# One transfer for adjacency, identity and columns; diagonal blocks kept and restored on chip; norm factors scaled in pairs

## The diff under test

The transposed adjacency, the identity and the column vectors become one array, `front`, filled by one transfer; X of both own graphs comes in one transfer ahead of it, and the later graphs come in pairs. ScalarE copies the four raw diagonal blocks aside before the identity is added and back after graph 3 has been normalized, in place of the second fetch; SyncE waits for nothing before the later transfers. The rows are summed in one reduction. One operation of GpSimd scales both factors of a norm by the degree factor, after both have been made. Graph 0 is normalized and split in two halves of two tiles. The statistics of graph 1 move ahead of the adjacency, those of graph 3 behind the first aggregate. TensorE's warming products change from 12 and 6 to 14 and 8, and the second set moves ahead of the wait for the degree factor.

```diff
...
 BLOCKS = {}
-for _name, _n in (("ident", 1), ("L0_W1", 2), ("L0_W2", 2),
+for _name, _n in (("L0_W1", 2), ("L0_W2", 2),
                   ("L1_Wg0", 1), ("L1_Wg1", 1), ("L1_Wih", 16), ("L1_Whh", 16),
...
 NBLOCKS = sum(n for _, n in BLOCKS.values())
-EARLY_BLOCKS = 5
+EARLY_BLOCKS = 4
...
-X_LOADS = [(b,) for b in range(OWN)] + [(b, b + 1) for b in range(OWN, GRAPHS, 2)]
+X_LOADS = [(b, b + 1) for b in range(0, GRAPHS, 2)]
...
         W = sb("W", [P, NBLOCKS, P])
-        COL = sb("COL", [P, NCOLS])
+        front = sb("front", [P, NT * NODES + P + NCOLS])
+        adjT = front[:, 0:NT * NODES].rearrange("p (t n) -> p t n", t=NT)
+        ident = front[:, NT * NODES:NT * NODES + P]
+        COL = front[:, NT * NODES + P:]
         ROW = sb("ROW", [P, len(ROWS), D])
...
         X = sb("X", [P, OWN, NT, D])
-        adjT = sb("adjT", [P, NT, NODES])
         adjN = sb("adjN", [P, NT, NODES])
...
-        adj_in, w_ident, w_early, w_late, vec_in, row_in = (
-            sem(n) for n in ("adj_in", "w_ident", "w_early", "w_late", "vec_in", "row_in"))
-        adjT_in = [sem(f"adjT_in{m}") for m in range(NT)]
+        adj_in, front_in, w_early, w_late, row_in = (
+            sem(n) for n in ("adj_in", "front_in", "w_early", "w_late", "row_in"))
+        diag_kept, diag_raw = sem("diag_kept"), sem("diag_raw")
         x_in = [sem(f"x_in{j}") for j in range(len(X_LOADS))]
...
-        def pool_scales(pool, j):
+        def pool_bias(pool, j):
             pool.wait_ge(ln_rstd, j + 1)
-            if j < LN_L1:
-                graphs = len(X_GROUPS[j])
-                scale = ln_of(RSTD, j).rearrange("p (b t) -> p b t", b=graphs)
-                g.tensor_tensor(scale, scale, dinv.unsqueeze(1).to_broadcast([P, graphs, NT]), ALU.mult).then_inc(ln_scale, 1)
-                pool.wait_ge(ln_scale, j + 1)
-            g.tensor_tensor(ln_of(NBIAS, j), ln_of(NMEAN, j), ln_of(RSTD, j), ALU.mult).then_inc(ln_bias, 1)
+            g.tensor_tensor(ln_of(NBIAS, j), ln_of(NMEAN, j), ln_of(RSTD, j), ALU.mult).then_inc(ln_scale if j < LN_L1 else ln_bias, 1)
+
+        def pool_degrees(pool, j):
+
+            pool.wait_ge(ln_scale, j + 1)
+            at, graphs = LN_AT[j], len(X_GROUPS[j])
+            for b in range(graphs):
+                both = AFFINE[:, :, at + NT * b:at + NT * (b + 1)]
+                last = g.tensor_tensor(both, both, dinv.unsqueeze(1).to_broadcast([P, 2, NT]), ALU.mult)
+            last.then_inc(ln_bias, 1)
...
             pool_power(pool, j)
-            pool_scales(pool, j)
+            pool_bias(pool, j)
+            if j < LN_L1:
+                pool_degrees(pool, j)
...
                     last.then_inc(own_norm, 1)
+                if j == 0 and i == 1:
+                    last.then_inc(norm_ok, 1)
             return last
-        def over_nodes_split(ps, high, low, start=True, stop=True, pe=None, parts=0):
+        def kept(b):
+
+            return b + 2
+
+        def over_nodes_split(ps, high, low, start=True, stop=True, pe=None, parts=0, low_ok=own_lo):
...
-                    pe.wait_ge(own_lo, parts + m // 2 + 1)
+                    pe.wait_ge(low_ok, parts + m // 2 + 1)
                 t.matmul(ps, low[:, m, :], matH[:, m, :], start=start and m == 0, stop=False)
...
                 x_load(0)
-                sp.dma_start(W[:, 0:1, :], d["blocks"][:, 0:1, :]).then_inc(w_ident, 16)
-                for m in range(NT):
-                    sp.dma_start(adjT[:, m, :], d["adjT"][:, m, :]).then_inc(adjT_in[m], 16)
-                sp.dma_start(COL[:], d["columns"]).then_inc(vec_in, 16)
+                sp.dma_start(front[:], d["front"]).then_inc(front_in, 16)
                 x_load(1)
+                sp.dma_start(W[:, 0:EARLY_BLOCKS, :], d["blocks"][:, 0:EARLY_BLOCKS, :]).then_inc(w_early, 16)
                 x_load(2)
-                sp.dma_start(W[:, 1:EARLY_BLOCKS, :], d["blocks"][:, 1:EARLY_BLOCKS, :]).then_inc(w_early, 16)
                 x_load(3)
-                x_load(4)
-
-                sp.wait_ge(mat_hi, NT)
-                sp.wait_ge(mat_lo_pool, 2)
-                sp.wait_ge(mat_lo_dve, 2)
-                sp.wait_ge(setup_sums, 1)
-                for m in range(NT):
-                    blk = slice(m * P, (m + 1) * P)
-                    sp.dma_start(adjT[:, m, blk], d["adjT"][:, m, blk]).then_inc(adj_in, 16)
                 sp.dma_start(adjN[:], d["adjN"]).then_inc(adj_in, 16)
-                for j in range(5, len(X_LOADS)):
+                for j in range(4, len(X_LOADS)):
                     x_load(j)
...
+                    act.wait_ge(front_in, 16)
+                    for m in range(NT):
+                        a.activation(Dg[:, m, :], adjT[:, m, m * P:(m + 1) * P], ACT.Copy).then_inc(diag_kept, 1)
                     for m in range(NT):
...
                             a.activation(rs_row[:], PS[0:RANK1, 6, :], ACT.Copy).then_inc(rs_ok, 1)
-                    act.wait_ge(vec_in, 16)
+                    act.wait_ge(deg_ok, 1)
+                    act.wait_ge(mat_lo_pool, 1)
+                    act.wait_ge(mat_lo_dve, NT - 1)
+                    act.wait_ge(diag_kept, NT)
+                    for m in range(NT):
+                        a.activation(adjT[:, m, m * P:(m + 1) * P], Dg[:, m, :], ACT.Copy).then_inc(diag_raw, 1)
                     for b in range(GRAPHS):
...
-                    pool.wait_ge(norm_ok, b + 1)
-                    pool.wait_ge(hi_ok, b + 1)
+                    pool.wait_ge(norm_ok, kept(b))
+                    pool.wait_ge(hi_ok, kept(b))
                     if b >= 2:
...
                 pool.wait_ge(const_ok, 2)
-                pool_power(pool, 0)
-                for m in range(2):
-                    pool.wait_ge(mat_hi, m + 1)
-                    g.tensor_tensor(matL[:, m, :], adjT[:, m, :], matH[:, m, :].bitcast(F32), ALU.subtract).then_inc(mat_lo_pool, 1)
+                for j in range(2):
+                    pool_power(pool, j)
+                    pool_bias(pool, j)
+                pool.wait_ge(mat_hi, 1)
+                g.tensor_tensor(matL[:, 0, :], adjT[:, 0, :], matH[:, 0, :].bitcast(F32), ALU.subtract).then_inc(mat_lo_pool, 1)
                 pool.wait_ge(deg_ok, 1)
...
                 pool.wait_ge(dinv_ok, 1)
-                pool_scales(pool, 0)
-                pool_rstd(pool, 1)
+                for j in range(2):
+                    pool_degrees(pool, j)
                 pool_rstd(pool, 2)
...
-                        pool.wait_ge(adj_in, 16 * (NT + 1))
+                        pool.wait_ge(adj_in, 16)
+                        pool.wait_ge(diag_raw, NT)
                         g.tensor_tensor(PB[:, m, :], adjN[:, m, :], adjT[:, m, :], ALU.add).then_inc(s_ok, 1)
...
-                    dve.wait_ge(norm_ok, b + 1)
+                    dve.wait_ge(norm_ok, kept(b))
                     if b >= 2:
...
+                def first_rows():
+
+                    for half in range(2):
+                        rows = slice(2 * half, 2 * half + 2)
+                        dve.wait_ge(norm_ok, half + 1)
+                        v.tensor_copy(hnH[:, 0, rows], hn[:, 0, rows]).then_inc(hi_ok, 1)
+                        dve.wait_ge(hi_ok, half + 1)
+                        v.tensor_tensor(hnL[:, 0, rows], hn[:, 0, rows], hnH[:, 0, rows].bitcast(F32), ALU.subtract).then_inc(lo_ok, 1)
+
...
-                    dve.wait_ge(hi_ok, b + 1)
+                    dve.wait_ge(hi_ok, kept(b))
                     v.tensor_tensor(hnL[:, b % 2], hn[:, b % 2], hnH[:, b % 2].bitcast(F32), ALU.subtract).then_inc(lo_ok, 1)
...
                     x_moments(0)
-                    dve.wait_ge(w_ident, 16)
+                    x_moments(1)
+                    dve.wait_ge(front_in, 16)
                     for m in range(NT):
                         blk = slice(m * P, (m + 1) * P)
-                        dve.wait_ge(adjT_in[m], 16)
+                        dve.wait_ge(diag_kept, m + 1)
                         v.tensor_tensor(adjT[:, m, blk], adjT[:, m, blk], ident, ALU.add).then_inc(diag_ok, 1)
-                        dve.wait_ge(diag_ok, m + 1)
-                        last = v.reduce_sum(colsum[:, m:m + 1], adjT[:, m, :], X_AXIS)
-                    step(last)
-
-                    dve.wait_ge(vec_in, 16)
+                    dve.wait_ge(diag_ok, NT)
+                    step(v.reduce_sum(colsum, adjT, X_AXIS))
+
...
                     v.tensor_scalar(rowsum, bank(6)[:, 0:NT], -1.0, None, ALU.add).then_inc(rowsum_ok, 1)
-                    for m in range(2, NT):
+                    for m in range(1, NT):
                         dve.wait_ge(mat_hi, m + 1)
                         v.tensor_tensor(matL[:, m, :], adjT[:, m, :], matH[:, m, :].bitcast(F32), ALU.subtract).then_inc(mat_lo_dve, 1)
-                    x_moments(1)
-                    high_part(0)
-                    low_part(0)
+                    first_rows()
                     x_moments(2)
...
                     low_part(1)
```

(37 more changed lines are left out.)

## The program it belongs to

```python
h = relu(layernorm(x));  x = x + L0(h, adj)   # degree-normalized aggregation, two batchnorms over all 16 graphs
h = relu(layernorm(x));  x = x + L1(h, adj)   # two graph convolutions, four window LSTMs
h = relu(layernorm(x));  x = x + L2(h, adj)   # two graph convolutions
h = relu(layernorm(x));  x = x + L3(h, adj)   # Laplacian convolution (largest eigenvalue), masked attention, MLP

def L0(features, A):
    A_norm = A + eye(n)
    deg = A_norm.sum(axis=0) + A_norm.sum(axis=1) - diagonal(A_norm)
    dinv = rsqrt(deg)
    A_hat = A_norm * dinv[:, None] * dinv[None, :]
    agg = einsum('nm,bmd->bnd', A_hat, features)
    h = relu(batchnorm(agg.reshape(-1, d) @ W1.T + b1))
    return batchnorm(h @ W2.T + b2).reshape(b, n, -1)
```

## The kernel as it stood

| what | us |
|---|---|
| median of 3 timed runs | 358.7 (358.51 to 360.17) |
| profiled execution, its own time | 360.92 |
| profiled execution, span of the slowest core | 359.1 |
| spans of the eight cores | 352.9 to 359.1 |
| first aggregation product starts | 24.14 |

### Profiler output for the unedited kernel

How to read it: one execution, slowest core, us unless ns; L and a number is a source line. 1 busy time by engine, 2 the same in 40 slices (tenths; PEclk the granted TensorE clock), 3 DMA queues, 4 the chain that set the end, 5 groups by cost and what they waited for, 6 DMA issues and landing times.

```text
span 359.1 us, 4982 instructions; the slowest of 8 cores (352.9 to 359.1 us)
## 1 busy us (share of the span) xinstructions
PE 320.2 (89%) x1647; PEld 229.2 (64%) x1647; DVE 222.6 (62%) x753; ACT 194.7 (54%) x425; POOL 87.6 (24%) x135
## 2 busy tenths in 40 slices
PE   7599999999889997999898999799988879888882
PEld 7576666666443345784577888676766645766742
DVE  2569877847568668222434455853267775899766
ACT  2266567666468855343553555454163156988740
POOL 3256676552000002000001010110020260055542
PEclk9569999999999999899999999899999987999997
DMA  6769900000000000000000000000000056400001
GB/s 142 248 166 282 347 12 4 0 0 0 2 0 0 1 0 3 0 0 2 0 0 0 2 1 2 0 0 0 2 2 0 2 117 135 101 2 0 3 3 58
DMA packets 5833, 14.69 MB, mean 41 GB/s; under 512 B 944, under 2 KB 2096, under 8 KB 5552
## 3 DMA queue, kind: packets, MB, share of 16 engines
q1 hardware_dynamic: 5808, 14.38, 14.6%
HBM read 10.71 MB, written 0.52 MB: 31 GB/s over the span
## 4 chain that ended last, share of the span: by engine, by line
PE 74%; DVE 13%; issue 4%; ACT 4%; DMA 2%; POOL 2%; SPq 0%; DVEq 0%; ACTq 0%; POOLq 0%
PE PS L1352 8%; PE PS L426 8%; PE PS L1337 8%; PE PS L1408 7%; PE PS L362 7%; PE PS L364 6%; PE PS L363 6%; PE PS L378 4%; PE PS L1421 3%; DMA adjT<-in_adjT 2%; PE PS L1564 2%; PE PS L370 2%; PE PS L1520 2%; DVE ST L317 1%; ACT GA L641 1%
## 5 line engine op out<-in xcount | busy, mean ns | idle before, releaser
L426 PE MATMUL PS<-powers 128*128 128x512 f32 x176 | 53.6, 436 | 7.5 <-DVE powers L483 4.0
L331 POOL TENSOR_TENSOR RSTD<-VE,MHALF 128x4 f32<-128x4 f32 (+2 forms) x29 | 29.0, 1000 | 120.4 <-DVE NMEAN L326 120.4
L426 PEld LDWEIGHTS PS<-powers 128*128 128x128 f32 x176 | 32.7, 196 | 19.9 <-issue 5.4
L641 ACT ACTIVATE GA<-PS,GB 128x128 f32<-128x128 f32 (+3 forms) x72 | 27.4, 425 | 29.0 <-PE PS L1421 16.7
L362 PE MATMUL PS<-mats,hnL 128*128 128x512 f32 x88 | 41.2, 469 | 0.2 <-DVE hnL L1042 0.2
L364 PE MATMUL PS<-mats,hnH 128*128 128x512 f32 x88 | 34.8, 396 | 0.0
L363 PE MATMUL PS<-mats,hnH 128*128 128x512 f32 x88 | 34.8, 396 | 0.0
L351 ACT ACTIVATE hn<-XR,NBIAS,RSTD 128x128 f32<-128x128 f32 x56 | 23.1, 484 | 19.9 <-POOL NBIAS L341 19.9
L964 DVE BATCH_NORM_STATS2 bst<-H 128x6 f32<-128x512 f32 x32 | 20.6, 685 | 18.2 <-ACT H L597 18.2
L1337 PE MATMUL PS<-aggS,W 128*128 128x512 f32 x64 | 30.0, 593 | 0.0
L1352 PE MATMUL PS<-hr,W 128*128 128x512 f32 x64 | 28.8, 605 | 0.0
(11 more groups left out here) (246 smaller groups left out, 640.9 us busy)
## 6 DMA issues: line engine op xcount, KB each, us to landing
XR<-in_x SPq DMA_DIRECT2D x7, 512.0 KB, 11.1
W<-in_blocks SPq DMA_DIRECT2D x1, 3008.0 KB, 23.6
powers<-qk SPq DMA_DIRECT2D x12, 128.0 KB, 2.4
mats<-qk SPq DMA_DIRECT2D x12, 128.0 KB, 2.4
adjT<-in_adjT SPq DMA_DIRECT2D x4, 256.0 KB, 8.6
adjN<-in_adjN SPq DMA_DIRECT2D x1, 1024.0 KB, 7.9
ROW<-in_rows SPq DMA_DIRECT2D x1, 704.0 KB, 16.0
X<-in_x SPq DMA_DIRECT2D x2, 256.0 KB, 5.9
```

The source lines that it names most:

```text
L331: g.tensor_tensor(ln_of(RSTD, j), ln_of(VE, j), MHALF[:, 0:LN_TILES[j]], ALU.pow).then_inc(ln_rstd, 1)
L426: last = t.matmul(bank(EIG[n % 2]), eig_src(s)[:, m, r * P:(r + 1) * P], eig_src(s)[:, m, :], start=m == 0, stop=m == NT - 1)
L641: a.activation(GA[:, k, gate, 0:width], gate_bank(k, n, gate), ACT.Tanh if gate == 2 else ACT.Sigmoid, bias=GB[:, 4 * (p - 1) + gate:4 * ( ...
```

## Expected

The setup up to the first aggregation was taken to bound the kernel, TensorE then working gapless at about 4.5 us a graph. 2.5 us gained less 1.3 lost gave 1.2 gained: 357.4 us, between 353.8 and 360.0.

## Timing with the edit

Slower: a run takes 1.2% more time than it did.

The changed kernel takes 364.0 us (median of 4 runs, 362.94 to 364.76) against 359.4 us before (4 runs): ratio 1.012, 95% interval 1.009 to 1.015. It is slower by 4.7 us. Averaged over the eight cores and the runs, the span of a core is 360.2 us; that of the kernel before is 355.3 us in 15 later runs. All figures leave out runs in which the cores of a die were slowed together. The profiled execution took 364.33 us, with a span of 362.5 us on its slowest core, core 3.

A forecast was written before the change was run, and what follows sets the result against it.

The forecast's parts named there:

- a cost of 1.0 us at the third aggregation: First pass: aggregate, statistics, factors and low part reach 8.2 us behind the first aggregation, TensorE free at 7.2; costs 1.0.
- 0.3 us for a busy VectorE afterwards: First pass, behind the first aggregation: a busy VectorE perhaps costs 0.3 us more, on top of the 1.0.
- 2.5 us gained in the setup: Setup up to the first aggregation: it starts earlier, a gain of 2.2 to 2.5 us; the sum used 2.5.
- the prediction's first aggregation at 21.9: End of the setup: the first aggregation starts at 21.9 us, formerly 24.1.
- The block was expected at 8.8 us: Setup loading: the whole adjacency, in longer packets, is in at 8.8 us, earlier by 1.8.
- The 32 passes of the column sums were expected to take 7.0 us: Setup on TensorE: 32 instead of 24 passes at 0.22 us each, 7.0 us, ending near 16.2, as before.
- 5.7 us (16.2 to 21.9): Setup, column sums' end to first aggregation: 16 warming passes fill the former 1.95 us wait, then degrees and row sums.
- The clock was expected to rise before 23.7: Setup on TensorE: with the wait filled, the clock, which rose near 23.7 us before, should rise earlier.
- The rival named in the prediction: Setup: block at 10, half clock until 23.7, first aggregation 24.4, late graph 2 rows; time 360.0; slower given 0.13.

## Looking back

### Why the prediction was wrong

The prediction was 357.4 us, a gain of 1.2; measured were 364.0 against 359.4, a loss of 4.7.

**The main cause.** VectorE's statistics of graph 3 were moved behind the first aggregate, in the first pass of 16 graphs, and those of graphs 6 and 7 by one graph. GpSimd's factors for graph 3, the low part of graph 2 and the third aggregation hang on the statistics of graph 3 in this order. TensorE waited 0.83 us there, and later the ring of GpSimd, ScalarE and VectorE no longer ran ahead of TensorE: the pass, taken from the start of the first graph's weight product to the end of the thirteenth's, grew from 56.3 to 59.0 us, by about as much on every core. With graph 3 alone put back in its place that stretch took 56.9 us and the kernel 361.5; with graphs 6 and 7 put back as well, 56.5 us and 360.1, ratio 1.0024 with an interval that touches 1, although the new loading, the copies and the joint scaling were all still there.

**The smaller cause.** The setup got longer instead of shorter: the first aggregation starts 1.6 us later in the mean of the cores. With the statistics of graphs 3, 6 and 7 back in their places, the mean span of a core was still 356.6 us against 355.3, so the setup costs at most 1.3 us on the mean core; in the time of the slowest core 0.2% is left, which isn't clear of zero.

**Right: a cost of 1.0 us at the third aggregation.** The prediction counted aggregate, statistics, factors and low part to 8.2 us behind the first aggregation. The trace has 33.22 less 24.90, or 8.3, a wait of 0.83, and a step of 5.57 us between the first two weight products in place of 4.48, so 1.1 us lost.

**Wrong in size: 0.3 us for a busy VectorE afterwards.** It was 2.77 less 1.1, or 1.7 us. The prediction priced the one wait and took TensorE's 4.48 us a graph for the limit of all that follows. The other engines have their own cycle: one turn of it, which serves two graphs, took 9.56 us in the changed kernel, and TensorE needs 8.96. Such a cycle is invisible while it has a lead, and the lead was what the moved statistics used up. In the kernel before GpSimd's low parts of every second graph start at 46.37, 55.79 and 65.20, so 9.42 and 9.41 us apart, while TensorE's weight products came 4.48 us apart up to the one at 61.08. That these engines run on a lead there follows from the two paces; its size was not measured. The longer steps late in that pass have another reason: TensorE itself has more to do, one more product at 65.57 and two at 74.73, for the largest eigenvalue that the last layer needs.

**Wrong in sign: 2.5 us gained in the setup.** In the mean of the cores 1.6 us were lost. The terms up to the end of the column sums failed; the one behind them held. The sum itself took 2.5, where the prediction's first aggregation at 21.9 gives 2.2 against 24.14.

- The block was expected at 8.8 us. It came at 10.1 in the mean of the cores and at 11.04 on the slowest. The prediction's own figure, 1.6 MB moved in the first 10 us, gives 10; the other 1.2 us were put down to longer packets, which gave little speed: in the stretches from 2 to 7 us the queues of the slowest core moved 116 to 277 GB/s after and 74 to 245 before, 1.0 and 0.9 MB in all. Holding back all later transfers ended the column sums 0.6 us earlier, and cutting the block in five parts 1.0 us earlier, each in one profiled execution. So the wait for the block as a whole seems to matter more than who shares the queues.
- The 32 passes of the column sums were expected to take 7.0 us and took 6.96 on the slowest core, but from 11.9 instead of 9.2. They ended at 17.8 in the mean instead of 16.2, and 3.1 us later than the 14.7 of before. The 16.2 of before that the prediction compared with was that of the slowest core.
- From the end of the sums to the first aggregation the prediction had 5.7 us (16.2 to 21.9). Measured were 6.0 on the slowest core (18.86 to 24.90) and 5.9 in the mean, against 7.4 before in the mean (14.7 to 22.1). This stretch, in which the warming passes now fill the wait for the degrees, thus became 1.5 us shorter (the prediction counted 2.2, from one core), and the later end of the sums took 3.1: together the 1.6 us by which the first aggregation is late.
- The clock was expected to rise before 23.7. That failed too: it rose there, as before (0.66 of full speed in the stretch from 23 to 24 us, against 0.67). It had fallen to half at 10, while TensorE waited for the block, idle from 7.1 to 11.9; it stayed at half through the column sums and the 16 warming passes, over 10 us without a gap, and rose during the products behind them. The Trainium skill, page "TensorE: Matmul & The Clock Gate", section "What's actually happening", says that "the default state is throttled, and activity releases the throttle"; the trace agrees in the direction of both steps, the fall to 0.51 in the idle stretch and the rise after the run of products.

**Read from one core.** The first aggregation of before was taken as 24.14, from the slowest core. The eight cores started at 20.34 to 24.14, in the mean at 22.1. Against that mean the predicted 21.9 would have been a gain of 0.2 us only; the changed kernel had 23.7, with its cores at 22.6 to 24.9.

**The rival named in the prediction.** The way to a slower kernel that the prediction named had the block at 10 us, the clock low until 23.7 and the first aggregation at 24.4, with a time of 360.0. Its setup is what happened (the block at 10.1 in the mean of the cores, the clock up only in the stretch from 23 to 24 us, the first aggregation at 24.90 on the slowest core); what it lacked was the longer first pass.

**What stays open.** The same move of the statistics of graph 3 alone, made in the kernel before, lengthened the first pass by 1.6 us and the mean span of a core by 1.8, but not the time: 359.7 us, ratio 1.0004 (0.9992 to 1.0017). So putting graph 3 back undoes most of the loss in the changed kernel, but moving it doesn't cause one by itself on the slowest core. The slowest cores of a run averaged 357.8 us before and 357.9 with the line moved, the fastest 353.0 and 356.0. The traces show where part of this comes from. From the end of the first pass to the end of the kernel the cores take 259.2 to 262.6 us, in all kernels profiled, and those with a mean clock of 0.955 to 0.957 over their span all take 262.4 or 262.5. Of the spans of the kernel before, 36 in 104 have a mean clock of 0.955 or 0.956; with the line moved none of 80 has. That a later start meets other stretches is the likely reason, and that this alone absorbs the 1.8 us was not tried.

The same holds for the changed kernel. Between the profiled executions, putting the statistics of graphs 3, 6 and 7 back saved 4.1 us of the mean span: 2.5 in the first pass, 0.3 in the setup and 1.3 behind the pass (261.5 to 260.2 us), where the two programs are the same. In the repeated runs it saved 3.65. There 10 of 32 spans of the changed kernel had a mean clock of 0.957 or less, and 8 of 80 with the statistics put back. So some 1 us of what the order is worth came with the clock of the later stages, and this part may be luck.

### What to carry to other kernels

When a producer is moved later, price the whole ring of engines that feeds the busy one, turn by turn, not only the first wait: a ring slower than the engine it feeds (9.56 against 8.96 us for two graphs) is hidden by its lead until the lead is spent. Work that fits in an idle stretch ahead of a dependent wait (1.92 us of VectorE here, 1.5 us of statistics) belongs ahead of it. And one transfer in place of five gives up the start on the first part: what used to run while the rest came in (8 of the 32 passes of the column sums, on the slowest core of the kernel before) then stands behind the last byte.

### What was new about the hardware

- TensorE was busy at 1.00 with the column sums for 6.96 us and the granted clock read 0.50 throughout, that is 1.2 GHz; it rose after the warming products and most of the products for the degrees had followed.
- With eight cores the time can stay still while the mean core gets slower: with the statistics of graph 3 moved in the kernel before, the mean span rose by 1.8 us and the time by less than 0.2%. In one execution of the kernel before, the eight cores took 259.2 to 262.5 us for what stands behind the first pass, with a mean clock over the span of 0.973 and 0.956 at the two ends. The spans of all cores have to be read, not the slowest alone.
- The same block transfer of 1,112 KB, the second in its queue on every core, let the work behind it start at 9.61 us on one core and at 11.04 on another of the same execution.
